# Second group's expert tiles in other PSUM banks, with the head of the next attention stage between their steps

**Profile.** The page is one execution under the profiler, slowest core; times in us unless marked ns, Lnnn a source line. Parts: engine busy times, 40 slices in busy tenths (PEclk is TensorE's granted clock), DMA queues, the critical chain, the costliest instruction groups (busy, mean ns, idle before and its releaser), DMA issues.

```text
span 2949.4 us, 52345 instructions
## 1 busy us (share of the span) xinstructions
PE 2473.0 (84%) x19582; PEld 1529.5 (52%) x19582; DVE 1868.1 (63%) x5205; ACT 1549.8 (53%) x2646; POOL 906.9 (31%) x1037
## 2 busy tenths in 40 slices
PE   3799999999999999999888878897659888888964
PEld 2354555545555555555544444587535444445863
DVE  6877777777777777776766665431378777752212
ACT  0467666676666667666644445543205444454431
POOL 6232332323323232332333322223431222221135
PEclk9799999999999999999988889999769888889987
DMA  4253332332422323332211220467522111104654
GB/s 114 68 153 103 93 114 79 98 103 83 127 80 87 110 87 108 96 98 81 78 55 50 65 59 13 125 178 208 139 74 67 56 53 58 56 21 137 205 173 122
DMA packets 158013, 285.56 MB, mean 97 GB/s; under 512 B 22264, under 2 KB 111992, under 8 KB 156024
## 3 DMA queue, kind: packets, MB, share of 16 engines
q1 hardware_dynamic: 149376, 264.23, 29.6%
q0 software_dynamic: 8384, 17.97, 2.2%
HBM read 227.33 MB, written 95.96 MB: 110 GB/s over the span
## 4 chain that ended last, share of the span: by engine, by line
PE 52%; DVE 20%; ACT 10%; issue 7%; POOL 5%; another core or an unknown queue 4%; DMA 2%; SPq 1%; POOLq 0%; DVEq 0%; ACTq 0%
PE bank L559 9%; DVE mx L1182 8%; PE bank L523 7%; PE bank L537 6%; PE bank L689 5%; PE bank L699 4%; PE bank L631 4%; PE bank L620 4%; ACT big L781 3%; PE bank L525 3%; PE bank L579 2%; PE bank L489 2%; POOL big L1467 1%; ACT fhT L814 1%
## 5 line engine op out<-in xcount | busy, mean ns | idle before, releaser
L1182 DVE TENSOR_REDUCE mx<-bank 128x4 f32<-128x512 f32 x1600 | 1050.4, 684 | 484.9 <-PE bank L525 418.5
L781 ACT ACTIVATE big<-bank,mshift 128x512 f32<-128x512 f32 x1040 | 686.4, 688 | 432.4 <-PE bank L537 427.0
L523 PE MATMUL bank<-KS,QS 96*128 96x512 bf16 (+3 forms) x2560 | 707.0, 316 | 130.2 <-DVE mx L1182 82.6
L537 PE MATMUL bank<-QS,KS 99*128 99x512 bf16 (+3 forms) x2560 | 631.5, 309 | 65.2 <-ACT big L783 33.8
L783 ACT ACTIVATE big<-bank 128x512 f32<-128x512 f32 x560 | 327.7, 599 | 461.7 <-PE bank L542 368.7
L1467 POOL TENSOR_SCALAR_AFFINE_SELECT big<-big 128x768 f32<-128x768 f32 (+1 forms) x416 | 265.6, 663 | 787.8 <-ACT big L781 787.8
L525 PE MATMUL bank<-mask_a,ident_b 128*128 128x128 bf16 x2560 | 503.9, 228 | 0.8 <-issue 0.8
L523 PEld LDWEIGHTS bank<-KS,QS 96*128 96x128 bf16 x2560 | 260.1, 102 | 467.4 <-DVE mx L1182 268.1
L559 PE MATMUL bank<-big,V 128*9 128x512 f32 (+3 forms) x5120 | 431.6, 442 | 19.4 <-POOL big L1467 13.1
L537 PEld LDWEIGHTS bank<-QS,KS 99*128 99x128 bf16 x2560 | 215.1, 100 | 203.9 <-issue 52.6
L525 PEld LDWEIGHTS bank<-mask_a,ident_b 128*128 128x128 bf16 x2560 | 261.6, 102 | 59.0 <-issue 35.6
(11 more groups left out here) (217 smaller groups left out, 3073.4 us busy)
## 6 DMA issues: line engine op xcount, KB each, us to landing
big<-e_pack SPq DMA_DIRECT2D x92, 578.0 KB
QS<-part_scr SPq DMA_DIRECT2D x480, 96.0 KB
KS<-part_scr SPq DMA_DIRECT2D x480, 96.0 KB
part_scr<-parts SPq DMA_DIRECT2D x80, 384.0 KB
x_rows<-in_alibi SPq DMA_DIRECT2D x47, 384.0 KB, 4.9
y_rows<-in_alibi SPq DMA_DIRECT2D x47, 384.0 KB, 5.3
big<-x_rows SPq DMA_DIRECT2D x92, 128.0 KB
y_rows<-big SPq DMA_DIRECT2D x92, 128.0 KB
```

What stands on the lines that cost most here:

```text
L523: mm(bk[:, col:col + w], Q[0:ROW_MAX, hh, t * P:(t + 1) * P], K[0:ROW_MAX, hh, 0:w], start=True, stop=False)
L537: last = mm(bk[:, col:col + w], K[0:ROWS, hh, t * P:(t + 1) * P], Q[0:ROWS, hh, t * P:T], start=(n == 0 or b + j < CLEARED), stop=(b + j < ...
L781: A(dst, src, ACT.Exp, bias=mshift[:]).then_inc(exp_done, 1)
L1182: v.tensor_reduce(dst, src, axis=AX.X, op=ALU.max).then_inc(a_used, 1)
```

**Starting point.**

| | us |
|---|---|
| median of 3 runs | 2964.3 (2955.52 to 2965.52) |
| profiled execution | 2951.13, span 2949.4 |
| PE busy | 2473.0 (84%) |
| DVE busy | 1868.1 (63%) |
| ACT busy | 1549.8 (53%) |
| POOL busy | 906.9 (31%) |
| first tiles round: its last GELU group starts at | 2111.46 |
| last tiles round: its last output add at | 2918.99 |

**Task.**

```python
x = x + _L0_attn_a_ref(_layernorm(x), ...)   # 4 layers: 16-head causal ALiBi attention, then a 512-wide FFN
x = x + _L0_ffn_ref(_layernorm(x), ...)      # round 0 of the experts
x = x + _L0_attn_b_ref(_layernorm(x), ...)   # rope attention, 16 heads of 8
x = x + _L0_ffn_ref(_layernorm(x), ...)      # round 1 of the experts

def _L0_ffn_ref(x, centroids, Wp, bp, W1, b1, W2, b2):
    ...                                      # distances of the projected rows to 8 centroids
    top_v, top_i = jax.lax.top_k(routing_logits, TOP_K)          # TOP_K = 2
    top_w = jax.nn.softmax(top_v, axis=-1)
    comb = jnp.sum(jax.nn.one_hot(top_i, E, dtype=x.dtype) * top_w[..., None], axis=2)
    h = jax.nn.gelu(jnp.einsum('bnd,edf->bnef', x, W1) + b1, approximate=False)
    y = jnp.einsum('bnef,efd->bned', h, W2) + b2
    return jnp.einsum('bne,bned->bnd', comb, y)
```

**Patch.** Tiles 31 to 45 of each round use banks 4 (columns), 5 and 7 (hidden) and bank 3 (output); the output bank is one for all tiles instead of two in turn. In round 0 the head of the rope stage (its first two iterations, 80 positions) is put between the half steps of these tiles: 3.3 positions a half step from half step 9 on, instead of one a half step from half step 13 on; what is left of the 80 follows the last tile. In round 0 one combine (at half step 7) stands beside the tiles instead of three, its gather begins at half step 0, and the gathers of streams 1 to 7 come in quarters of two indirect DMAs at positions of the rope jobs, streams 4 to 7 in iterations 0 to 3. In round 1 six streams are combined beside the tiles, every five half steps from half step 4, instead of four, every six from half step 7.

```diff
@@ -74,7 +74,7 @@
 TAIL_LEAD, TAIL_RATE = 4, 1.5
-HEAD_LAG = 13
+HEAD_LAG, HEAD_RATE = 8, 3.3
...
@@ -188,7 +188,8 @@
         mT_ps = bankF[:, 0:T // 2].bitcast(BF16)
-        bankX, bankH, bankY = bank[0], bank[1:3], bank[3:5]
+        bankY = bank[3]
+        bankX, bankH = [bank[0], bank[4]], [bank[1:3], [bankPV, bankR]]
         bankT = [bankF, bankR]
...
@@ -353,23 +354,29 @@
                         lambda n: rope(-2 + n // CHUNKS, n % CHUNKS))
-            for n in range(-2 * CHUNKS + 2 * GTILES[1] - HEAD_LAG, JOBS * CHUNKS):
+            for n in range(JOBS * CHUNKS):
                 rope(n // CHUNKS, n % CHUNKS)
...
             p = 0
-            for h in range(2 * ETILES):
+            for h in range(2 * GTILES[0]):
                 while p < min(2 * CHUNKS, TAIL_LEAD + TAIL_RATE * h):
                     tail(p)
                     p += 1
                 tile(round_, h // 2, h % 2)
-                q = h - 2 * GTILES[0]
-                if q >= 0:
-                    finish(round_, q)
-                    if head and q >= HEAD_LAG:
-                        head(q - HEAD_LAG)
+            n = 0
+            for q in range(2 * GTILES[1]):
+                while head and n < HEAD_RATE * (q - HEAD_LAG):
+                    head(n)
+                    n += 1
+                finish(round_, q)
+                h = 2 * GTILES[0] + q
+                tile(round_, h // 2, h % 2)
             finish(round_, 2 * GTILES[1])
+            while head and n < 2 * CHUNKS:
+                head(n)
+                n += 1
...
@@ -407,9 +414,19 @@
         ROUTE = ENC - JOBS
-        COMBINE_FROM, COMBINE_EVERY = (HEAD_LAG - 2, 7), 6
-        COMBINE = {4: (-2, 25), 5: (-2, 35), 6: (-1, 10), 7: (-1, 20)}
-        COMBINE_BESIDE = 4
+        COMBINE_FROM, COMBINE_EVERY, COMBINE_BESIDE = (7, 4), (6, 5), (1, STREAMS[0])
+        COMBINE = {1: (-2, 27), 2: (-1, 8), 3: (-1, 28), 4: (0, 28), 5: (1, 28), 6: (2, 28), 7: (3, 28)}
+        GATHER = {1: (-2, 15), 2: (-2, 36), 3: (-1, 16), 4: (0, 20), 5: (1, 20), 6: (2, 20), 7: (3, 20)}
+
+        def gather_buffer(S):
+            return 0 if 4 <= S < JOBS else S % 2
+
+        def gathers(S):
+            return sum(gather_buffer(n) == gather_buffer(S) for n in range(S + 1))
+
+        def beside(i):
+
+            return i >= GTILES[0]
...
@@ -514,7 +531,7 @@
                         elif rope_job:
-                            pe.wait_ge(ey_added, ETILES)
+                            pe.wait_ge(ey_added, GTILES[0])
                     elif j > 0 or c >= 3:
...
@@ -529,6 +546,8 @@
                         pe.wait_ge(m_loaded, 48 * (b + j + 1))
+                        if j == 0 and rope_job:
+                            pe.wait_ge(ey_added, ETILES)
                     if j > 0 or c >= 2:
...
@@ -677,26 +696,32 @@
                 for h in range(2):
-                    last = nc.tensor.transpose(bankX[:, h * P:(h + 1) * P], xrows[i % DEEP][:, h, :], ident[:])
+                    last = nc.tensor.transpose(bankX[beside(i)][:, h * P:(h + 1) * P], xrows[i % DEEP][:, h, :], ident[:])
                 last.then_inc(ex_ready, 1)
...
                 pe.wait_ge(exT_ready, n + 1)
+                if i == GTILES[0]:
+                    jobs = ENC + round_ * JOBS
+                    pe.wait_ge(slots_ready, JOBS * (round_ + 1))
+                    pe.wait_ge(ot_done, QUADS * jobs)
+                    pe.wait_ge(x_added, 2 * jobs - 1)
+                    pe.wait_ge(f_added, 2 * ENC - 1)
                 for ft in range(FT):
                     if n >= 1 and ft % 2 == 0:
                         pe.wait_ge(egelu_done, FT * (n - 1) + ft + 2)
-                    mm(bankH[ft // 2][:, (ft % 2) * TILE:(ft % 2 + 1) * TILE], W1[i % DEEP][:, ft * P:(ft + 1) * P],
+                    mm(bankH[beside(i)][ft // 2][:, (ft % 2) * TILE:(ft % 2 + 1) * TILE], W1[i % DEEP][:, ft * P:(ft + 1) * P],
                        xcols[n % 2], start=True, stop=True).then_inc(eh_ready, 1)
...
                 pe.wait_ge(egelu_done, FT * (n + 1))
-                if n >= 2:
-                    pe.wait_ge(ey_added, n - 1)
+                if n >= 1:
+                    pe.wait_ge(ey_added, n)
                 for h in range(2):
                     for ft in range(FT):
-                        last = mm(bankY[n % 2][:, h * D:(h + 1) * D], hT[n % 2][:, ft, h * P:(h + 1) * P],
+                        last = mm(bankY[:, h * D:(h + 1) * D], hT[n % 2][:, ft, h * P:(h + 1) * P],
                                   W2[i % DEEP][:, ft, :], start=(ft == 0), stop=(ft == FT - 1))
...
@@ -833,7 +858,7 @@
                 act.wait_ge(ex_ready, n + 1)
-                A(xcols[n % 2], bankX[:, 0:TILE], ACT.Copy).then_inc(exT_ready, 1)
+                A(xcols[n % 2], bankX[beside(i)][:, 0:TILE], ACT.Copy).then_inc(exT_ready, 1)
...
@@ -848,7 +873,7 @@
                         act.wait_ge(eh_ready, FT * n + ft + 2)
-                    A(hT[n % 2][:, ft, :], bankH[ft // 2][:, (ft % 2) * TILE:(ft % 2 + 1) * TILE], ACT.Gelu,
+                    A(hT[n % 2][:, ft, :], bankH[beside(i)][ft // 2][:, (ft % 2) * TILE:(ft % 2 + 1) * TILE], ACT.Gelu,
                       bias=B1[i % DEEP][:, ft:ft + 1]).then_inc(egelu_done, 1)
...
@@ -905,7 +930,7 @@
                 if S >= JOBS and M < 2:
-                    dve.wait_ge(combined, JOBS)
+                    dve.wait_ge(combined, 4)
                 for t in range(TT):
...
@@ -1070,11 +1095,11 @@
                 M = S % JOBS
-                dve.wait_ge(y_gathered[S % 2], 16 * 2 * TT * (S // 2 + 1))
+                dve.wait_ge(y_gathered[gather_buffer(S)], 16 * 2 * TT * gathers(S))
                 for k in range(2):
                     for t in range(TT):
                         row = xs[:, M * TT + t, :]
-                        last = v.scalar_tensor_tensor(out=row, in0=yg[S % 2][:, k * TT + t, :],
+                        last = v.scalar_tensor_tensor(out=row, in0=yg[gather_buffer(S)][:, k * TT + t, :],
                                                       scalar=wts[:, M, k, t:t + 1], in1=row,
...
@@ -1278,7 +1303,7 @@
                     dve.wait_ge(y_stored[n % 3], 16 * (n // 3))
-                v.tensor_tensor(yrows[n % 3], bankY[n % 2][:, 0:2 * D].rearrange("p (h d) -> p h d", h=2),
+                v.tensor_tensor(yrows[n % 3], bankY[:, 0:2 * D].rearrange("p (h d) -> p h d", h=2),
                                 B2[i % DEEP].unsqueeze(1).broadcast_to([P, 2, D]), ALU.add).then_inc(ey_added, 1)
...
@@ -1288,13 +1313,13 @@
             def finish(round_, q):
-                S, at = divmod(q - COMBINE_FROM[round_], COMBINE_EVERY)
-                if at == 0 and 0 <= S < COMBINE_BESIDE:
+                S, at = divmod(q - COMBINE_FROM[round_], COMBINE_EVERY[round_])
+                if at == 0 and 0 <= S < COMBINE_BESIDE[round_]:
                     combine(round_ * JOBS + S)
-                if round_ == 0 and q == HEAD_LAG - 1:
-                    rope_ln()
+                    if round_ == 0:
+                        rope_ln()
                 if round_ == 1 and q == 2 * GTILES[1]:
-                    for S in range(JOBS + COMBINE_BESIDE, 2 * JOBS):
+                    for S in range(JOBS + COMBINE_BESIDE[1], 2 * JOBS):
                         combine(S)
...
@@ -1427,23 +1452,25 @@
-            def gather(S):
-                m = S % JOBS
-                if first_of_group(S):
-                    for n in range(3):
-                        done = S // JOBS * ETILES + (GTILES[0] if m == 0 else ETILES)
-                        pool.wait_ge(y_stored[n], 16 * len(range(n, done, 3)))
-                if S >= 2:
-                    pool.wait_ge(combined, S - 1)
-                if S % 2 == 1:
-                    pool.wait_ge(x_scattered[0], 16 * TT * JOBS * (S // JOBS + 1))
-                    pool.wait_ge(x_scattered[1], 16 * TT * JOBS * (S // JOBS + 1))
-                elif S < 2:
-                    pool.wait_ge(y_ready, ENC)
-                for c in range(2 * TT):
+            def gather(S, k):
+
+                buf = gather_buffer(S)
+                if k == 0:
+                    if first_of_group(S):
+                        for n in range(3):
+                            done = S // JOBS * ETILES + (ETILES if S % JOBS else GTILES[0])
+                            pool.wait_ge(y_stored[n], 16 * len(range(n, done, 3)))
+                    if S < 2:
+                        pool.wait_ge(y_ready, ENC)
+                    for n in range(2 if buf == 1 else 0):
+                        pool.wait_ge(x_scattered[n], 16 * TT * JOBS * (S // JOBS + 1))
+                    before_it = [n for n in range(S) if gather_buffer(n) == buf]
+                    if before_it:
+                        pool.wait_ge(combined, before_it[-1] + 1)
+                for c in range(2 * k, 2 * k + 2):
                     g.indirect_dma_start(
-                        out=yg[S % 2][:, c, :], out_offset=None, in_=y_rows,
```

(32 more changed lines are left out.)

**Estimate beforehand.** Bounds: TensorE and loads while tiles run, then the rope head's latency until the first exponential. Overlap gains 22 us, plus 5 and minus 5 cancel, half step 7 evens out, round 1 gains nothing: 2942 us, range 2912 to 2972.

**Outcome.** The edit cost 0.65% of the run time.

The changed kernel took 2980.81 us (median of 10 runs, 2973.53 to 2987.95) against 2960.13 us before (10 runs, 2953.23 to 2969.12): a ratio of 1.0065, 95% interval 1.0049 to 1.0081. It is slower by 20.7 us. The profiled executions took 2970.03 us after and 2951.13 us before, with spans of 2968.3 and 2949.4 us, so the two traces show 18.9 us of it.

The account below looks back on a forecast made before the run.

Parts of the forecast that it names:

- Overlap in the head: Rope head behind round 0's last tile: its first pass A shares TensorE's 34.5 us idle time with tiles, two thirds counted, 22 us.
- plus 5 and minus 5: Gathers no longer in one block ahead of the splits, against four combines in iterations with busier VectorE: 5 us each way.
- VectorE at half step 7 of round 0: Beside round 0's tiles: VectorE stands some 10 us for the first gather; rope's layernorm, ending earlier, gives about as much back.
- Round 1: Round 1's tiles and end: two more combines leave the end, the 10.49 us wait stays; nothing gained, within 5 us.
- The strongest way to be slower: Beside the tiles: SyncE's two in-order waits for stored parts stop tile loads, ending at 2980 us; slower by over 0.5%: 0.17.

**Why the prediction was wrong.**

**The main cause.** The change moved 32 indirect gathers, those of streams 4 to 7, out of the head of the rope stage into rope iterations 0 to 3, where TensorE, VectorE and ScalarE have work nearly all the time. While GpSimd issues a burst of eight, VectorE and ScalarE stand for up to 6 us at a time, and TensorE, which waits for them, is granted a lower clock behind it (0.66 in the 10 us after the first burst, against 1.00 without the gathers). The rope stage took 524.4 us against 484.6 us. With these gathers left out of the changed kernel it took 489.5 us, and the kernel 2937.95 us (ratio to before 0.990, interval 0.9884 to 0.9917) instead of 2980.81 us (1.0065, 1.0049 to 1.0081). That is a difference of 1.6%, and still more than the whole loss when the other kernels that keep these gathers are taken instead (ratios 1.0017 to 1.003).

**Overlap in the head.** The prediction put pass A of the first rope job beside the tiles. It counted on two thirds of the 34.5 us for which TensorE had idled behind the last tile (2130 to 2200 us), and took them as 22 us (they are 23). The first rope exponential came 25.8 us earlier. The size fits, but the reason only in part: the kernel before, with the same 32 gathers left out, took 15.3 us less from the last tile to the first exponential (78.2 against 93.5 us). So about 10 us of the 25.8 are left for the overlap (25.8 - 15.3, from single traces), and the rest is work that was moved past the mark. The overlap was counted at twice its size. Without these gathers in either, the kernels took 2937.95 us (ratio 0.990) and 2945.73 us (ratio 0.994, 0.992 to 0.9959): what else the change does is worth some 8 to 12 us of gain.

**The step that failed.** It was the sentence that priced the moved gathers and combines at "plus 5 and minus 5": 5 us won as the gathers leave the head, 5 us lost to four combines (2.3 us of VectorE each) in busier iterations. The gathers themselves, in the iterations, had no price in it, and no reason was given for that. By single traces they cost 15.3 us in the head and 26 to 35 us in the iterations, about 1 us each: the rope stage took 489.5 us without them, against 524.4 us in the changed kernel and 515.4 us in a kernel that has the same rope stage and differs only in round 1. The combines' 5 us fits: with them and without the gathers the rope stage was 4.9 us longer than before (489.5 against 484.6 us). With the combines' arithmetic out and the gathers kept the kernel took 2972.74 us (ratio 1.0023, 1.0007 to 1.0038). As single traces of that stretch differ by up to 9 us, that run shows that the combines aren't the main cause, and doesn't give their price.

The trace of before held the sign. Beside every burst of eight scatters in its first rope iterations ScalarE and VectorE waited for "remote", a semaphore whose sender the profile doesn't name, for 5.27 and 6.53 us in one iteration, as the timelines of the two engines show:

```profile
2321.12 0.60 ACT L783 ACTIVATE big<-bank 128x512 f32<-128x512 f32 x1 [5.27 <-remote]
...
2321.07 0.69 DVE L1182 TENSOR_REDUCE mx<-bank 128x4 f32<-128x512 f32 x1 [6.53 <-remote]
```

The prediction read the same word beside the tiles, where ScalarE had stood 13.58 us (until 2061.38) and VectorE 19.96 us (until 2868.19), as the tiles' loads alone, and did not ask why it stood also where there are no tiles. Both waits lie beside gathers: GpSimd issued 16 in a row from 2043.48 to 2063.22 us, and 24 from 2833.80 to 2863.97. From 1850 us to the end of this trace, 230.5 of the 232.8 us for which VectorE and ScalarE waited for "remote" are waits that overlap such a burst. After the change round 1 has 24 gathers in a row from 2846.44 to 2876.15 us, and ScalarE's timeline there reads:

```profile
2880.48 1.57 ACT L876 ACTIVATE big<-bank,big 128x256 f32<-128x256 f32 x4 [31.08 <-remote]
```

No run left out the gathers beside the tiles, so how much of these waits is theirs and how much the tiles' loads' stays open.

**VectorE at half step 7 of round 0.** Forecast was a stand of some 10 us and as much given back by the earlier layernorm of the rope stage. VectorE stood 12.35 us, the first combine began at 2053.33 us instead of 2066.82 us, and the layernorm behind it at 2055.67 instead of 2069.16 us. The stand held; what the earlier layernorm gave back wasn't measured by itself. VectorE's timeline after the change:

```profile
2053.33 2.31 DVE L1102 SCALAR_TENSOR_TENSOR xs<-fp_sb,wts,xs 128x128 f32<-128x128 f32 x8 [12.35 <-DMA fp_sb<-y_rows,slots]
```

**Round 1.** Forecast was nothing gained, within 5 us: the tiles took 5.8 us longer, the rest 0.9 us less, 4.9 us lost together. The last gathers still stand behind the last tile, as forecast. With four streams combined beside the tiles again the stretch took 232.5 us, against 235.2 us in the changed kernel and 229.4 us before; with before's own order in another kernel it was 233.7 us, and in four more kernels with the changed order 234.8 to 243.0 us. The changed order was longer in every trace; whether the earlier combines or the single output bank do it stays open.

**The strongest way to be slower** was put at SyncE's in-order wait for the stored parts, with 2980 us. The time agrees, the mechanism doesn't: up to the first rope exponential, where those waits lie, the kernel was 25.8 us ahead. The kernel was slow in the rope iterations behind it. That the number came out is luck.

The Trainium skill, "DMA: Bandwidth & Descriptors", section "Anatomy of one DMA — SWDGE (gpsimd) path", fits a DMA issued by GpSimd at 2.0 us plus its bytes at 436 GB/s, which makes an estimate of 2.15 us for the 64 KB of a gather. At the end of the kernel before, the last gather began at 2941.81 us and the combine that waited for it at 2944.34 us, 2.5 us, so this case's trace is near it. That is the price of waiting for one gather. It isn't the price of the gather to engines that wait for none, which is what decided here.

**What to carry to other kernels.**

Price an indirect DMA by what it does to all engines, not by the issuing engine's time: here some 1 us each beside full work, and half of that where the other engines wait anyway. Before such work is moved to make a mark come earlier, ask what the mark gains because work left it; a run without that work in both places tells it. Before a wait with an unnamed releaser is put down to a cause, look at what else runs in each such place: one that stands beside the same kind of instruction in several stages is a mechanism to be found before a prediction. Spreading the gathers over an iteration, one at a time, didn't take their cost away (2967.40 us, ratio 1.0017, 1.0002 to 1.0031, against before, where leaving them out gave 0.990).

**What the runs showed of the hardware.**

Eight indirect gathers of 64 KB slowed TensorE, VectorE and ScalarE, none of which waited for their data. In 10 us beside them TensorE made 68 matmuls, and VectorE was busy 2.65 us and ScalarE 2.28 us; beside eight direct DMAs of the same size, issued by GpSimd at the same place into the same buffer, it was 107 matmuls, 6.38 and 5.15 us; beside neither 99, 7.18 and 5.80 us. The software queue moved the same bytes in both kernels. Its line on the page (packets, MB, share of 16 engines) of the changed kernel:

```profile
q0 software_dynamic: 8384, 17.97, 2.3%
```

And of the kernel with direct copies:

```profile
q0 software_dynamic: 8384, 17.97, 2.2%
```

GpSimd was busy 0.94 to 1.07 us with each indirect one, and 4.43 us with eight direct ones. With direct copies (one run) the rope stage took 495.8 us, with none 489.5 us, with the gathers 515.4 and 524.4 us, so most of the cost is not in the transfer of the bytes. The copies differ from the gathers in two things: their addresses don't come from a table of indices, and they read neighbouring rows. The two weren't tried apart. Through what the engines are held isn't shown either, as the trace doesn't name the sender of the semaphore they wait for.
